# Rows of ones made on chip, first maxima sent by ScalarE, gate guards one group later

## What was changed

The transfers that wrote ones into both buffers of stack_k, with their semaphore and their place in the list, are gone. In their place GpSimd fills slots 4 to 7 of the first buffer (2,048 columns of bf16 in 128 partitions) at the head of its constants, and the whole second buffer (4,096 columns) behind the fill of v_sb; the loads of the stacks, which leave the rows of ones untouched, wait for the fills. In the first buffer's slots 0 to 3, whose copies write all 128 rows, ScalarE's copy becomes an Identity activation with a bias that is one in the rows concerned; VectorE forms that bias once from the identity matrix. For groups 0 and 1 the two transfers of mtr are issued by ScalarE behind its copy into neg_t, in place of SyncE. The guard of a batch's gates, VectorE work, moves from slot 14 of group 1 + b to slot 8 of group 2 + b.

```
-    put(0, 25, ("ones",))
     for b in range(B):
-        put(1 + b, 14, ("guard", b))
+        put(2 + b, 8, ("guard", b))
...
+        def load_maxima(queue, g):
+            b, s0, n = g // NG, (g % NG) * PAIR, MPIECES * PAIR * NT
+            for a in range(HALVES):
+                row = a * ROWT + KROWS
+                queue.dma_start(stack_q[b % 2][row:row + MPIECES, s0:s0 + PAIR, :].rearrange("r h (n s) -> r (h n) s", s=P),
+                                neg_t[g % 2][a * n:(a + 1) * n, :]).then_inc(mrow_ld[g % 4], 16)
+
+        LATE = slice(2 * PAIR, SLOTS_H)
...
# SyncE
+                    if side:
+                        sp.wait_ge(ones_done, min(b, 1) + 1)
                     if b:
                         load_stack(sp, b, side, 0, SLOTS_H, stack_ld[b])
...
-                elif it == ("ones",):
-                    sp.wait_ge(lifted, 2 * PAIR)
-                    for slot in range(PAIR, 2 * PAIR):
-                        sp.wait_ge(freed(("spread", 1, slot)), reads(("spread", 1, slot)))
-                    sp.wait_ge(ones_done, 1)
-                    for i in range(2):
-                        for a in range(HALVES):
-                            row = a * ROWT + KROWS
-                            sp.dma_start(stack_k[i][row:row + MPIECES, :, :].rearrange("r h (n s) -> r (h n) s", s=P),
-                                         ones_b[0:MPIECES, :].unsqueeze(1).broadcast_to([MPIECES, SLOTS_H * NT, P])
-                                         ).then_inc(ones_ld, 16)
-                elif it[0] == "mtr":
...
+                elif it[0] == "mtr" and it[1] >= 2:
                     sp.wait_ge(freed(it), reads(it))
...
+                    load_maxima(sp, it[1])
# GpSimd
             def constants():
-                pool.memset(ones_b[:, :], 1.0).then_inc(ones_done, 1)
+                pool.memset(ones_b[:, :], 1.0).then_inc(const_done, 1)
+                pool.memset(stack_k[0][:, LATE, :], 1.0).then_inc(ones_done, 1)
...
                         pool.memset(v_sb[i][:, :, :, DK:DK + 1], 1.0).then_inc(vset_done, 1)
+                    pool.memset(stack_k[1][:, :, :], 1.0).then_inc(ones_done, 1)
# TensorE
-                        pe.wait_ge(ones_ld, 16 * 2 * HALVES)
# ScalarE
+            def lift(side, slot, rows):
+                to = (stack_q, stack_k)[side][0][:, slot, :]
+                if side == 0:
+                    return nc.scalar.copy(to, rows)
+                act.wait_ge(rows_done, 1)
+                return nc.scalar.activation(to, rows, ACT.Identity, bias=one_rows[:, 0:1])
...
                     nc.scalar.copy(neg_t[g % 2][:, :], m).then_inc(freed(it), 1)
+                    if g < 2:
+                        act.wait_ge(freed(it), reads(it))
+                        load_maxima(act, g)
# VectorE
+                    columns = ident[:, :].rearrange("p (a r) -> p a r", a=HALVES)[:, :, KROWS:ROWT]
+                    dve.wait_ge(ident_done, 1)
+                    nc.vector.tensor_reduce(one_rows[:, :], columns, AX.XY, ALU.add).then_inc(rows_done, 1)
```

More of the change, by code:

```diff
@@ L272, in block_kernel @@
         off = sb("off", [P, B, NT])
+        one_rows = sb("one_rows", [P, 1])
         xhat = sb("xhat", [P, NT, D])
@@ L351, in block_kernel @@
         b2_ld = sem("b2_ld")
-        ones_ld = sem("ones_ld")
         half_done, half_ld = sem("half_done"), sem("half_ld")
@@ L366, in block_kernel @@
         picks_zero, picks_done, picked, lifted = sem("picks_zero"), sem("picks_done"), sem("picked"), sem("lifted")
-        off_done = sem("off_done")
+        off_done, rows_done = sem("off_done"), sem("rows_done")
         ident_done, const_done, ones_done, vset_done = sem("ident_done"), sem("const_done"), sem("ones_done"), sem("vset_done")
@@ L395, in block_kernel @@
         out_done = sem("out_done")
-        CONSTS = 7
+        CONSTS = 8
         FILLS = 16 * 2 * FILL_PARTS
@@ L466, in _ @@
                         load_stack(sp, 0, side, 2 * PAIR, SLOTS_H, stack_ld[0])
-                elif it == ("ones",):
-                    sp.wait_ge(lifted, 2 * PAIR)
-                    for slot in range(PAIR, 2 * PAIR):
-                        sp.wait_ge(freed(("spread", 1, slot)), reads(("spread", 1, slot)))
-                    sp.wait_ge(ones_done, 1)
-                    for i in range(2):
-                        for a in range(HALVES):
-                            row = a * ROWT + KROWS
-                            sp.dma_start(stack_k[i][row:row + MPIECES, :, :].rearrange("r h (n s) -> r (h n) s", s=P),
-                                         ones_b[0:MPIECES, :].unsqueeze(1).broadcast_to([MPIECES, SLOTS_H * NT, P])
-                                         ).then_inc(ones_ld, 16)
-                elif it[0] == "mtr":
-                    g = it[1]
-                    b, s0, n = g // NG, (g % NG) * PAIR, MPIECES * PAIR * NT
-                    sp.wait_ge(freed(it), reads(it))
[L482 to L486, removed]
+                elif it[0] == "mtr" and it[1] >= 2:
+                    sp.wait_ge(freed(it), reads(it))
+                    load_maxima(sp, it[1])
                 elif it == ("load",):
@@ L1006, in _ @@
                         act.wait_ge(picked, 2 * slot + side + 1)
-                        nc.scalar.copy((stack_q, stack_k)[side][0][:, slot, :], lift_ps(side, slot)).then_inc(lifted, 1)
+                        lift(side, slot, lift_ps(side, slot)).then_inc(lifted, 1)
                 elif kind == "spread":
                     side, slot = it[1:]
-                    nc.scalar.copy((stack_q, stack_k)[side][0][:, slot, :], full(it)).then_inc(freed(it), 1)
+                    lift(side, slot, full(it)).then_inc(freed(it), 1)
                 elif kind == "v":
```

## What the kernel has to compute

```
mod = (silu(c) @ wmod).reshape(B, 6, 1, D);  sa, ca, ga, sb, cb, gb = mod
ga, gb = sign(g) * max(|g|, 0.25)                        # the gates, guarded
h = layernorm(x) * (1 + ca) + sa
q, k = rope(h @ wq.T), rope(h @ wk.T);  v = h @ wv.T     # 16 heads of 8
x = x + ga * softmax(causal(q @ k.T / sqrt(8))) @ v @ wo.T
h = layernorm(x) * (1 + cb) + sb
x = x + gb * moe(h)          # 8 experts, top 2, capacity 320, gelu MLP 128 -> 512 -> 128
```

## The kernel as it stood

| | us |
|---|---|
| median of 3 runs | 400.48 (396.36 to 401.69) |
| profiled execution, its own time | 398.15 |
| its span | 396.4 |
| TensorE busy | 275.0 (69%) |
| VectorE busy | 229.2 (58%) |
| ScalarE busy | 154.8 (39%) |
| GpSimd busy | 155.8 (39%) |

### Profiler output for the unedited kernel

One profiled execution on the slowest core, in us unless ns is written; L12 is line 12 of the kernel. 1 busy time (PEld: TensorE's weight loads), 2 busy tenths in 40 slices (PEclk: granted clock), 3 DMA queues, 4 the chain that ended last, 5 costly groups with the idle time before them and its releaser, 6 DMA issues.

```text
span 396.4 us, 6853 instructions
## 1 busy us (share of the span) xinstructions
PE 275.0 (69%) x2549; PEld 171.1 (43%) x2550; DVE 229.2 (58%) x591; ACT 154.8 (39%) x233; POOL 155.8 (39%) x204
## 2 busy tenths in 40 slices
PE   3688389578885779389885988354139999999200
PEld 2333144223452343245432543142128999999200
DVE  4647688376777358358692393048635665562216
ACT  4456157536563564255742266311007333333000
POOL 6819000437018393503125050717700455457520
PEclk9969679787999688879997598865558999999855
DMA  5168670304581324560001005100123333311057
GB/s 172 28 172 198 168 127 2 122 2 137 129 119 61 124 76 134 129 102 2 4 8 50 0 2 149 62 7 9 41 78 121 109 118 115 118 51 61 35 134 195
DMA packets 37633, 34.41 MB, mean 87 GB/s; under 512 B 4315, under 2 KB 33860, under 8 KB 37600
## 3 DMA queue, kind: packets, MB, share of 16 engines
q1 hardware_dynamic: 30712, 23.33, 24.3%
q0 software_dynamic: 3712, 9.07, 6.9%
q10 hardware_dynamic: 3176, 1.58, 1.5%
HBM read 17.27 MB, written 16.92 MB: 86 GB/s over the span
## 4 chain that ended last, share of the span: by engine, by line
PE 44%; DVE 16%; issue 10%; POOL 9%; another core or an unknown queue 7%; ACT 6%; SPq 3%; DMA 3%; POOLq 1%; ACTq 0%; DVEq 0%
PE ps L929 9%; PE ps L712 7%; PE ps L841 7%; PE ps L914 7%; DVE mx L1174 4%; PE ps L720 3%; ACT probs L1027 3%; PE ps L851 2%; SPq L410 2%; PE ps L763 1%; POOL slot_dram L672 1%; PE ps L776 1%; ACT probs L1062 1%; PE ps L862 1%
## 5 line engine op out<-in xcount | busy, mean ns | idle before, releaser
L1027 ACT ACTIVATE probs<-ps 128x1024 f32<-128x1024 f32 x80 | 81.4, 1022 | 90.3 <-PE ps L720 73.5
L1174 DVE TENSOR_REDUCE mx<-ps 128x2 f32<-128x768 f32 (+1 forms) x96 | 79.1, 863 | 30.2 <-PE ps L720 21.8
L681 POOL DMA_INDIRECT back_dram<-probs,dst x40 | 40.0, 1001 | 52.6 <-DVE probs L1315 40.9
L841 PE MATMUL ps<-probs,v_sb 128*32 128x256 f32 (+3 forms) x512 | 53.2, 491 | 4.4 <-issue 2.2
L720 PE MATMUL ps<-halves 64*128 64x128 bf16 (+2 forms) x640 | 52.8, 246 | 0.0
L672 POOL DMA_INDIRECT slot_dram<-h,slot x32 | 32.5, 1014 | 41.2 <-DVE h L1275 32.0
L712 PE MATMUL ps<-stack_q,stack_k 50*128 50x512 bf16 (+3 forms) x256 | 34.6, 332 | 14.4 <-DMA stack_q<-neg_t 7.6
L1062 ACT ACTIVATE probs<-ps,b_t 128x640 f32<-128x640 f32 x32 | 25.3, 795 | 40.3 <-PE ps L914 37.8
L720 PEld LDWEIGHTS ps<-halves 64*128 64x128 bf16 x640 | 31.5, 104 | 15.8 <-issue 4.5
L929 PE MATMUL ps<-rope_s,probs 128*128 128x128 f32 x320 | 37.4, 275 | 0.5 <-issue 0.5
L929 PEld LDWEIGHTS ps<-rope_s,probs 128*128 128x128 f32 x320 | 36.7, 192 | 0.8 <-issue 0.8
(11 more groups left out here) (174 smaller groups left out, 451.6 us busy)
## 6 DMA issues: line engine op xcount, KB each, us to landing
piece_q<-piece SPq DMA_DIRECT2D x24, 128.0 KB
piece_k<-piece SPq DMA_DIRECT2D x24, 128.0 KB
slot_dram<-empty POOLq DMA_DIRECT2D x8, 330.0 KB, 3.8
probs<-slot_dram SPq DMA_DIRECT2D x8, 330.0 KB
stack_q<-piece_q SPq DMA_DIRECT2D x6, 384.0 KB, 6.2
stack_k<-piece_k SPq DMA_DIRECT2D x6, 384.0 KB, 9.6
back_dram<-empty POOLq DMA_DIRECT2D x8, 256.0 KB, 4.0
rope_c<-in_L_ffn_W SPq DMA_DIRECT2D x8, 256.0 KB
```

What stands on the lines that cost most here:

```text
L681: pool.indirect_dma_start(back_dram[:, :], bass.IndirectOffsetOnAxis(ap=dst[:, e, n:n + 1], axis=0), y_sb[e % 2][:, n, :], None, bounds_ch ...
L841: last = nc.tensor.matmul(ps_o[VW * j:VW * (j + 1), kc * P:S], v_sb[b % 2][:, kc, h, :], probs[:, g % 2, u, a, col:col + w], start=(kc == ...
L1027: nc.scalar.activation(probs[:, g % 2, u, :, :], pair(it), ACT.Exp, scale=SCALE).then_inc(exp_done, 1)
L1174: last = nc.vector.tensor_reduce(mx[g % 2][:, :, j, tiles - 1], to[:, :, col:col + tiles * P], AX.X, ALU.max)
```

## Timing with the edit

New time over old: 1.0096, so slower.

The changed kernel is slower by about one per cent: its median is 400.73 us (396.72 to 402.84, 34 runs), against 396.75 us for the kernel before in the same comparison, a ratio of 1.0096 with a 95% interval of 1.0076 to 1.0116. (With 34 runs the kernel before has a lower median than the 400.48 of its first three.) The ratios in this document compare the fast runs alone and leave out those of a slower state, so a ratio can differ a little from the quotient of the two medians. The profiled execution took 401.05 us, its span is 399.3 us and its mean granted clock 0.811.

The account below looks back on a forecast made before the run. TensorE was taken to wait for the first group's maxima, idling 6.86 us. The sum, 5 less 1.8, plus 1.5, less 1, gave about 3.7 us earlier: 396.8 us, range 392.0 to 400.6.

Parts of the forecast that it names:

- The first group's maxima come earlier: First group's second pass: with ScalarE issuing right behind its own copy, the first matmul can start about 5 us earlier.
- The added fill delays the start by 1.8 us: Kernel start: GpSimd's fill of half a stack, ahead of the v_sb fill, makes the whole start about 1.8 us later.
- The other fill, of a whole stack, lies in idle time: GpSimd's constants: the other fill, some 3.5 us, lies in idle time.
- The gain is carried to the end since the later work follows in order: From the first group to the kernel's end: about 3.7 us earlier, carried through because later work follows in order.
- The clock gives back 1.5 us: After the first group's pause: TensorE's granted clock was 0.53; a shorter pause returns part of that, some 1.5 us.
- The guards, VectorE's lost hiding place and ScalarE's issue time cost 1 us: Around the shortened pause: VectorE's 4.54 us of work less hidden, moved guards and ScalarE's issuing beside exponentials take off 1 us.
- The way to the other side, 402 us: Strongest contrary case: new fill delays the start in full, reductions and guards fill the time won; end near 402 us.

## Afterwards

### Why the prediction was wrong

The forecast was some 3.7 us faster, 396.8 us from the 400.48 of the first three runs; measured was 0.96 per cent slower, 400.73 us against 396.75 us, with an interval of 0.76 to 1.16 per cent. The forecast's base, three runs, lay 3.7 us above the median of 34, so the miss is larger than the two times suggest: 3.7 us less was forecast and 4.0 us more was measured. The main cause: the second group's maxima (the row maxima that its second pass over the scores subtracts) land only when the load of the second batch's stacks ends, whichever engine issues them. TensorE was ready for that pass at 55.37 us where the kernel before was at 56.59, but started it at 57.57 us against 57.31. This swallows what the first group wins, and the added fill's delay of the start works against it as well; a longer wait and, in this trace, a slower clock follow. This explains why nothing was gained; how the time came to be one per cent longer is shown only in part, as part of the loss falls late in the span (below).

- **The first group's maxima come earlier: right in direction, too large.** The first matmul of the second pass was to start 5 us earlier, the late start aside. ScalarE issued the maxima at 41.10 us where SyncE had at 45.36, but they landed 2.7 us after the end of issue instead of 1.2, and TensorE still waited 3.42 us of the 6.86. That matmul started 2.35 us earlier (45.59 us against 47.94) with the late start in it, and 4.0 us earlier (43.95 us) with the added fill moved out of the way.
- **The added fill delays the start by 1.8 us: right.** The fill of half a stack at the head of GpSimd's constants took 1.80 us, and ScalarE's copy for v_sb, behind which the queries and keys wait, came at 21.49 us instead of 19.45. With the fill moved behind that of v_sb and nothing else changed, that copy was back at 19.42 us and the second group started at 55.43 us instead of 57.57; the ratio to the kernel before on that chip was 0.996 (0.9913 to 1.0007), against 1.0059 to 1.012 for the changed kernel in three comparisons elsewhere.
- **The other fill, of a whole stack, lies in idle time: right.** It ran from 21.29 to 24.82 us, and GpSimd's next work began at 29.34 after 4.52 us of idleness.
- **The gain is carried to the end since the later work follows in order: this is the step that failed.** The list keeps the order, but the second group's second pass waits for a transfer whose landing hangs on what else the DMA engines carry. Its maxima, issued 2.3 us earlier than before (50.43 us against 52.77), let it start at 57.57 us against 57.31, because, as the next run shows, the stack load of the second batch held them up; it filled the DMA engines to 57 us (their mean busy share was 1.02 from 50 to 57 us and 0.00 from then to 64). With the load held back until these maxima had landed, and nothing else changed, they landed 1.2 us after the end of their issue in place of 5.9, the group started at 55.72 us, and the kernel took 392.25 us, a ratio of 0.9941 (0.9903 to 0.9979) to the kernel before on the same chip. With SyncE issuing the first two groups' maxima as of old, the first group started 1.1 us later than in the changed kernel, but the second at 57.89 us and group 12 of the 16 at the same 205.6 us: ScalarE's issue brought nothing past the second group.
- **The clock gives back 1.5 us: wrong.** With the first group's pause shorter, part of the time at the low clock (0.53 of full speed behind the pause) was to return. But the second pass of that group ran at the low level in both kernels, its first pair of matmuls taking 0.61 us before and after, in spite of a pause of 3.42 us instead of 6.86. And behind the wait of 2.20 us at the second group the granted clock was 0.51 from 57 to 64 us, the level of 1.2 GHz, where the kernel before had 1.00 after its wait of 0.72. Of two more traces of the changed kernel, one with a wait of 2.43 us had 0.54 there and one with a wait of 1.23 us had 1.00.
- **The guards, VectorE's lost hiding place and ScalarE's issue time cost 1 us: not confirmed, not refuted.** With the guards put back the kernel was at 1.0077 (1.004 to 1.0114) where the changed kernel was at 1.0059 (1.0023 to 1.0096) on the same chip: no gain, though 1 us, a quarter of a per cent, lies within these intervals. With SyncE issuing the first maxima again the kernel was at 1.0013 (0.9971 to 1.0056) on a chip where the changed kernel was not measured and the kernel with the guards put back, ScalarE issuing, was at 1.004 (0.9995 to 1.0085): a cost of ScalarE's issuing behind group 12 stays open.
- **The way to the other side, 402 us, by the late start in full and the guards and reductions filling the time won: half right.** The late start was there, 2.0 us at ScalarE's copy; what filled the time won was the stack load, for which TensorE waited 2.20 us.

With both mended, the fill moved and the load held, the kernel took 395.50 us where the changed kernel took 400.67 us on the same chip: ratios of 0.993 (0.9882 to 0.9978) and 1.012 (1.0061 to 1.018) to the kernel before. So mending the two causes takes back more than the whole loss. How much of it each mends isn't shown: the load held alone reached 0.9941 on another chip, no worse than both edits within the intervals. Not settled, too, is how the loss splits along the span. The traces put the changed kernel 0.2 us ahead of to 3.1 us behind the kernel before at the first exponential of group 12 (204 to 206 us), and the rest of the 4 us comes later. The next two groups, to about 240 us, run beside GpSimd's eight indirect transfers; this stretch took 34.1 us in three traces of the changed kernel and 31.4 and 31.8 in two of the kernel before, but 27.9 and 34.1 us for one and the same program, the changed kernel with the guards put back, on two chips. What sets its length isn't known.

What the Trainium skill says on the page "DMA: Bandwidth & Descriptors", section "Issuing engines are not separate DMA queues", bears on the failed step: transfers issued by different engines run on the same 16 DMA engines and interleave, and issuing on several engines saves issue time alone. This case's traces agree that the issuing engine doesn't decide when the maxima land: the second group started at 57.57 us with ScalarE's queue and at 57.89 us with SyncE's.

### What to carry to other kernels

When a transfer on the critical path is issued earlier, look at what fills the DMA engines when the next transfer of its kind goes out; a bulk load that isn't needed yet is worth holding behind a small one that is. Here the load was issued at 45.83 us and first read at 68.87; held until 53.13 it was still there in time, and holding it brought the kernel to 0.9941 of the kernel before, while the change of issuing engine brought nothing past the second group. Work that replaces transfers belongs where its engine idles: the same 1.8 us of fill delayed ScalarE's copy by 2.0 us at the head of GpSimd's constants and not at all behind the fill of v_sb. And read a lead at one place as a gain only after the next fixed event, here a load's end, has been found and has moved too.

### What the runs showed of the hardware

A transfer of small rows (256 bytes each, two transfers of 4 KB) on a queue of its own landed no sooner than one on the loaded queue: with a load of 1.5 MB in flight on SyncE's queue, the maxima on ScalarE's queue landed 5.9 us after the end of issue and those on SyncE's queue 5.1 us after it, the passes that wait for them starting at 57.6 and 57.9 us, when the load was through. With the load held back, and the DMA engines' busy share at 0.03 or less, they took 1.2 us. A fill by GpSimd took the same time for 2,048 columns of two-byte and of four-byte numbers, 1.80 us and 1.80 to 1.84 us, and 3.53 us for 4,096 two-byte columns.
